# Deferred row normalisation split between ScalarE and VectorE, and the last attention chunk reordered

**Trace summary.** How to read it: one execution, slowest core, us unless ns; L and a number is a source line. 1 busy time by engine, 2 the same in 40 slices (tenths; PEclk the granted TensorE clock), 3 DMA queues, 4 the chain that set the end, 5 groups by cost and what they waited for, 6 DMA issues and landing times. The chain is left out here.

```text
span 1979.8 us, 26830 instructions
## 1 busy us (share of the span) xinstructions
PE 1791.8 (91%) x8625; PEld 1472.4 (74%) x8625; DVE 1305.1 (66%) x3316; ACT 693.4 (35%) x1200; POOL 706.9 (36%) x569
## 2 busy tenths in 40 slices
PE   7899999989899989999989898687999968889887
PEld 5678788878778878888867676566999956667665
DVE  5557675786686787686676787431688845556556
ACT  3244333334323333333333333233555532323221
POOL 2223210052141052141061152503777745433442
PEclk9999999999999999999999999889999988898898
DMA  5358965455645445655455663202899953222112
GB/s 196 126 214 330 350 242 198 149 194 209 245 161 185 167 171 201 222 199 179 166 192 198 222 217 128 66 22 95 293 323 318 320 179 92 82 71 82 61 46 76
DMA packets 139983, 355.78 MB, mean 180 GB/s; under 512 B 26582, under 2 KB 37718, under 8 KB 128344
## 3 DMA queue, kind: packets, MB, share of 16 engines
q1 hardware_dynamic: 101752, 309.33, 44.8%
q10 hardware_dynamic: 17632, 33.04, 4.7%
q0 software_dynamic: 20480, 11.94, 2.2%
HBM read 256.34 MB, written 153.09 MB: 207 GB/s over the span
## 5 line engine op out<-in xcount | busy, mean ns | idle before, releaser
L66 PE MATMUL a_q_ps<-a_wq,a_xq 128*128 128x512 f32 x512 | 203.2, 397 | 6.6 <-DMA a_wq<-wq_split 6.6
L1810 POOL DMA_INDIRECT s_got<-expert_rows,slot_all x128 | 136.6, 1067 | 185.8 <-DVE s_y L1916 127.6
L67 PE MATMUL a_q_ps<-a_wq,a_xq 128*128 128x512 f32 x512 | 202.8, 396 | 0.0
L68 PE MATMUL a_q_ps<-a_wq,a_xq 128*128 128x512 f32 x512 | 202.5, 396 | 0.0
L902 DVE SCALAR_TENSOR_TENSOR a_sq<-a_q_exp,a_sq 128x512 f32<-128x512 f32 x128 | 92.8, 725 | 154.6 <-ACT a_sq L693 153.5
L691 ACT ACTIVATE a_q_exp<-a_q_ps 128x512 f32<-128x512 f32 x128 | 76.7, 599 | 319.6 <-PE a_q_ps L68 278.2
L536 POOL TENSOR_TENSOR shared_weights<-a_raw,shared_weights 128x512 fp32r<-128x512 f32 x64 | 83.2, 1301 | 275.8 <-ACT shared_weights L673 275.4
L912 DVE SCALAR_TENSOR_TENSOR a_q_exp<-a_sq,a_ksum 128x128 f32<-128x128 f32 x512 | 178.5, 402 | 0.0
L927 DVE TENSOR_TENSOR a_st<-a_tr_ps,a_st 128x512 fp32r<-128x512 f32 x128 | 88.0, 688 | 104.7 <-ACT a_st L698 104.5
L519 POOL TENSOR_TENSOR a_rstd<-a_mv,a_power 128x1 f32<-128x1 f32 x32 | 17.7, 552 | 341.0 <-DVE a_mv L845 338.2
L562 POOL DMA_INDIRECT slot_rows<-a_x_norm,a_slot_of x112 | 119.3, 1065 | 48.8 <-issue 30.3
(11 more groups left out here) (304 smaller groups left out, 4994.8 us busy)
## 6 DMA issues: line engine op xcount, KB each, us to landing
a_wq<-wq_split SPq DMA_DIRECT2D x56, 1024.0 KB, 7.0
x_turned_split<-shared_weights SPq DMA_DIRECT2D x32, 512.0 KB, 2.6
a_xq<-x_turned_split SPq DMA_DIRECT2D x32, 512.0 KB, 5.3
slot_rows<-a_x_res SPq DMA_DIRECT2D x8, 2048.0 KB, 14.0
e_x_in<-slot_rows SPq DMA_DIRECT2D x32, 512.0 KB, 5.7
e_up<-in_up SPq DMA_DIRECT2D x32, 512.0 KB, 5.9
e_down<-in_down SPq DMA_DIRECT2D x32, 512.0 KB, 5.0
expert_rows<-e_y ACTq DMA_DIRECT2D x32, 512.0 KB, 6.2
```

The source lines that it names most:

```text
L66: pe.matmul(out, lhs[0], rhs[0], start=first, stop=False, skip_group_check=True)
L67: pe.matmul(out, lhs[0], rhs[1], start=False, stop=False, skip_group_check=True)
L68: return pe.matmul(out, lhs[1], rhs[0], start=False, stop=last, skip_group_check=True)
L1810: pool.indirect_dma_start(got[:, r, k, :], None, rows, bass.IndirectOffsetOnAxis(ap=slot_all[:, n, k:k + 1], axis=0), bounds_check=NSLOT - ...
```

**Starting point.**

- time, median of 3 runs: 1993.05 us (1984.40 to 1993.72)
- the profiled execution: time, span: 1981.63 us, 1979.8 us
- busy, share of the span: PE 91%, DVE 66%, POOL 36%, ACT 35%
- attention stage, to about: 1375 us
- last stage, from about: 1604 us
- mean granted TensorE clock: 0.95

**Computes.**

```python
x = hidden_states                                  # 4 x 1024 x 512, float32
x = x + layernorm(attention(layernorm(x)))         # linear attention, 16 heads of 128, 4 key heads, elu(.) + 1
n = layernorm(x)
# feed-forward on n: 32 experts of 256 slots, 4 chosen per token, and a shared part
logits = n @ gate_w.T
topk_idx, topk_w = route_tokens(sigmoid(logits), bias_corr)
h  = relu2(einsum('ecd,ehd->ech', xe, up_w))       # xe: rows of n, scattered to expert slots
ye = einsum('ech,edh->ecd', h, down_w)
routed = (ye[e_flat, pos] * topk_w).sum over 4     # rows gathered back, weighted, summed
shared = relu2(n @ shared_up_w.T) @ shared_down_w.T
x = x + layernorm(routed + shared)
```

**Patch.** In the last stage the jobs (finishing one tile) are taken one behind: where the statistics of tile n are computed, tile n-1 in job order is scaled and stored. The scale and shift go to ScalarE, as Identity with scale rstd and bias -mean x rstd; VectorE computes this bias (`offset`) and still adds the residual. ScalarE's two hidden intermediates, `relu` and `hid`, get two buffers each, as does the second one of the fill pieces (`sq`). On GpSimd the deviation of an old tile goes ahead of the gather.
For the last attention chunk, the residual add goes from GpSimd to VectorE, its input loads start earlier, the scatters of chunk 6 are spread otherwise (4, 4, 4, 4 instead of 4, 5, 4, 3), two of the turned tiles use another PSUM bank, the matmuls that count places come behind in the slot, and two slots swap with fills. The semaphores p_mid and d_z are renamed mid and a_z.

```diff
+LATE_SCATTERS = {(0, 1): (0, 4), (0, 3): (4, 8), (1, 3): (8, 12), (2, 0): (12, 16)}
...
             slot(NCH, 2, 3)
+            slot(NCH, 3, 0)
             fill(5)
-            slot(NCH, 3, 0)
-            fill(6)
             slot(NCH, 3, 1)
             slot(NCH, 3, 2)
+            fill(6)
...
-                    if g == 0 and e is not None:
+                    if g == 0 and e is not None and c < NCH:
...
+                if (c, g, t) == (NCH - 1, 3, 3):
+                    load_res(c, 0)
+                    load_res(c, 1)
...
-                if e1 is not None and (g, t) in ((1, 0), (1, 1)):
+                if e1 is not None and c < NCH and (g, t) in ((1, 0), (1, 1)):
...
+                    elif c == NCH:
+                        if (g, t) in LATE_SCATTERS:
+                            scatter(e2, *LATE_SCATTERS[g, t])
...
-                    keep_turned_norm(e1, 1, kb_ps)
+                    keep_turned_norm(e1, 1, ka_ps if c == NCH else kb_ps)
...
-                    act.wait_ge(d_fh, k)
+                    act.wait_ge(d_fh, max(k - 1, 0))
                     act.wait_ge(t_tr, LIVE)
-                    act.activation(sq[:, 0, :], q_exp[:, :], ACT.Square).then_inc(a_first, 1)
+                    act.activation(sq[:, k % 2, :], q_exp[:, :], ACT.Square).then_inc(a_first, 1)
                     act.wait_ge(a_first, 3 * k + 2)
                     act.wait_ge(t_fd, max(TPC * (k - 1), 0))
-                    act.activation(wq[:, k % 2, 0, :], sq[:, 0, :], ACT.Copy).then_inc(a_first, 1)
+                    act.activation(wq[:, k % 2, 0, :], sq[:, k % 2, :], ACT.Copy).then_inc(a_first, 1)
...
+            def residual(e, tiles):
+                for t in tiles:
+                    dve.wait_ge(in_res[t % 2], 16 * (2 * e + t // 2 + 1))
+                    dve.wait_ge(d_y, TPC * e + t + 1)
+                    dve.tensor_tensor(acc[:, t, :], acc[:, t, :], x_res[:, t % 2, :], ALU.add).then_inc(mid, 1)
...
                         normal_output(e1, (2, 3))
+                        if c == NCH:
+                            residual(e1, (0, 1))
                     if (g, t) == (1, 1):
+                        if c == NCH:
+                            residual(e1, (2, 3))
...
-                    if g == 0 and e2 is not None:
+                    if g == 0 and e2 is not None and c < NCH:
                         pe.wait_ge(d_kv, tiles)
                         places(e2)
-                    if g == 2 and e1 is not None:
+                    if g == 2 and e1 is not None and c < NCH:
                         pe.wait_ge(d_kv, tiles)
                         pe.wait_ge(a_xn, TPC * e1 + 1)
                         turn_norm(e1, 1, kb_ps)
+                    if g == 2 and c == NCH:
+                        turn_norm(e1, 1, ka_ps)
...
+                if (g, t) == (0, 0) and c >= NCH:
+                    places(e2)
...
-        relu, hid = sb("relu", [P, CH]), sb("hid", [P, CH])
+        relu, hid = sb("relu", [P, 2, CH]), sb("hid", [P, 2, CH])
...
+        shift = sb("shift", [P, 2])
...
+        jobs = {}
+        for c in range(NB):
+            for f in range(FB):
+                jobs[c, f] = [n for n in (finish_due(c, f), OLD_AT.get((c, f))) if n is not None]
...
+        def before_it(n):
+            return finishes[f_at[n] - 1] if f_at[n] > 0 else None
...
-                if finish_due(c, f) is not None:
-                    result(finish_due(c, f))
-                if (c, f) in OLD_AT:
-                    load_old(OLD_AT[c, f] + 2)
-                    result(OLD_AT[c, f])
+                for n in jobs[c, f]:
+                    if before_it(n) is not None:
+                        result(before_it(n))
+                        if old(before_it(n)):
+                            load_old(before_it(n) + 2)
...
+                    deviation(OLD_AT[c, f])
                     gather(g_at[OLD_AT[c, f]] + 2)
-                    deviation(OLD_AT[c, f])
...
+            def scaled(n):
+                i = f_at[n]
+                r = i % 2
+                act.wait_ge(d_shift, i + 1)
+                act.wait_ge(st_out[r], 16 * (i // 2))
+                act.activation(z[:, r, :], tile(n), ACT.Identity, bias=shift[:, r:r + 1],
+                               scale=rstd[:, r:r + 1]).then_inc(a_z, 1)
...
-                act.wait_ge(a_sq, k)
-                act.activation(relu[:, :], up_ps[f % 2][:, :], ACT.Relu).then_inc(a_relu, 1)
+                act.wait_ge(a_sq, max(k - 1, 0))
+                act.activation(relu[:, f % 2, :], up_ps[f % 2][:, :], ACT.Relu).then_inc(a_relu, 1)
                 act.wait_ge(a_relu, k + 1)
-                act.wait_ge(a_hid, k)
-                act.wait_ge(d_hid, k)
-                act.activation(hid[:, :], relu[:, :], ACT.Square).then_inc(a_sq, 1)
+                act.wait_ge(a_hid, max(k - 1, 0))
+                act.wait_ge(d_hid, max(k - 1, 0))
+                act.activation(hid[:, f % 2, :], relu[:, f % 2, :], ACT.Square).then_inc(a_sq, 1)
                 act.wait_ge(a_sq, k + 1)
                 if last(c) and f < KC:
                     act.wait_ge(t_up, c * FB)
                 else:
                     act.wait_ge(t_down, TPC * c * FB if last(c) else max(TPC * (k - 1), 0))
-                act.activation(split_hidden(c, f)[0], hid[:, :], ACT.Copy).then_inc(a_hid, 1)
+                act.activation(split_hidden(c, f)[0], hid[:, f % 2, :], ACT.Copy).then_inc(a_hid, 1)
                 if f % 2 == 0:
                     turned(c + 1, f // 2)
-            walk(before, slot, lambda: None)
+                for n in jobs[c, f]:
+                    if before_it(n) is not None:
+                        scaled(before_it(n))
+
+            def after():
+                scaled(before_it(NT - TPC - 1))
+                scaled(NT - TPC - 1)
+                for t in range(TPC):
+                    scaled(NT - TPC + t)
+            walk(before, slot, after)
...
+            def offset(n):
+                i = f_at[n]
+                r = i % 2
+                dve.wait_ge(p_rstd, i + 1)
+                dve.wait_ge(a_z, max(i - 1, 0))
+                dve.scalar_tensor_tensor(out=shift[:, r:r + 1], in0=mv[:, r, 0:1], scalar=-1.0, in1=rstd[:, r:r + 1],
+                                         op0=ALU.mult, op1=ALU.mult).then_inc(d_shift, 1)
+
             def finish(n):
                 i = f_at[n]
                 r = i % 2
-                dve.wait_ge(p_rstd, i + 1)
-                dve.wait_ge(st_out[r], 16 * (i // 2))
-                dve.tensor_scalar(z[:, r, :], tile(n), mv[:, r, 0:1], rstd[:, r:r + 1], ALU.subtract,
-                                  ALU.mult).then_inc(d_z, 1)
-                dve.wait_ge(d_z, i + 1)
+                dve.wait_ge(a_z, i + 1)
                 dve.wait_ge(in_x1[r], 16 * (i // 2 + 1))
                 dve.tensor_tensor(z[:, r, :], z[:, r, :], x_mid[:, r, :], ALU.add).then_inc(d_out, 1)
 
...
                 if f == 1 and c > 0:
                     for t in range(TPC):
                         close(c - 1, t)
-                if finish_due(c, f) is not None:
-                    statistics(finish_due(c, f))
-                    finish(finish_due(c, f))
-                if (c, f) in OLD_AT:
-                    add_rows(OLD_AT[c, f])
-                    statistics(OLD_AT[c, f])
-                    finish(OLD_AT[c, f])
+                for n in jobs[c, f]:
+                    if before_it(n) is not None:
+                        offset(before_it(n))
+                    if old(n):
+                        add_rows(n)
+                    statistics(n)
+                    if before_it(n) is not None:
+                        finish(before_it(n))
                 if f % 2 == 1:
                     add_rows((c + FIRST) * TPC + f // 2)
 
             def after():
+                offset(before_it(NT - TPC - 1))
                 statistics(NT - TPC - 1)
+                finish(before_it(NT - TPC - 1))
+                offset(NT - TPC - 1)
                 finish(NT - TPC - 1)
                 for t in range(TPC):
                     close(NB - 1, t)
                     statistics(NT - TPC + t)
+                    offset(NT - TPC + t)
                     finish(NT - TPC + t)
             walk(before, slot, after)
```

More of the change, by code:

```diff
@@ L200, in phase_attention @@
         p_rstd1, p_rstd2 = sem("p_rstd1"), sem("p_rstd2")
-        d_y, p_mid, d_norm = sem("d_y"), sem("p_mid"), sem("d_norm")
+        d_y, mid, d_norm = sem("d_y"), sem("mid"), sem("d_norm")
         t_xn, a_xn = sem("t_xn"), sem("a_xn")
@@ L374, in load_res @@
                     sp.wait_ge(st_zero, 16 * 2 * G)
-                sp.wait_ge(p_mid, max(TPC * e + t - 1, 0))
+                sp.wait_ge(mid, max(TPC * e + t - 1, 0))
                 sp.dma_start(x_res[:, t % 2, :], d["x"][e * TPC + t, :, :]).then_inc(in_res[t % 2], 16)
@@ L443, in slot @@
                     if g == 1 and e is not None:
-                        sp.wait_ge(p_mid, TPC * (e + 1))
```

(33 more changed lines are left out.)

**Outcome.** Change in run time: -4.9%.

| | before | after |
|---|---|---|
| time, median | 1993.38 us | 1892.74 us (1891.01 to 1895.90, 4 runs) |
| ratio, 95% interval | 1 | 0.9507 [0.9477, 0.9537] |
| span of the profiled execution | 1979.8 us | 1890.1 us |
| mean granted clock of TensorE | 0.95 | 0.969 |

The two medians are 100.6 us apart, the two profiled spans 89.7 us: the profiled execution before (1981.63 us) was quicker than each of the four timed ones. What follows compares the two traces.

A forecast was written before the change was run, and what follows sets the result against it. TensorE was to bind the last stage (48 slots of 24 matmuls, 267 us). The last stage's 70 us plus 12 us at the end of attention gave 82 at best, less a few for stalls and clock: 1915 us, 1892 to 1942.

The forecast's parts named there:

- That the wait for the deviation, and not the load of an engine, held the stage: Last stage: nothing saturated; DVE waits 125.3 us over 32 jobs for a deviation that takes GpSimd some 0.6 us.
- That finishing a job one job later makes its deviation ready in time: Last stage: finished one job later, a job has its deviation ready when asked for; the wait was 4.5 to 5.3 us.
- the old tile's wait of 5.3 us and the other tile's 4.5 us: Last stage: the wait in front of the scaling was put at 4.5 to 5.3 us.
- That moving 32 scalings to ScalarE and doubling its hidden buffers help: Last stage: 32 scalings of 0.55 us move from DVE to ScalarE, 70% idle, whose hidden buffers are doubled.
- The new stage by parts: Last stage built from 1612 us: parts from first chunk to tail, ending near 1907 instead of 1980, 70 us less.
- The few us that I took off the gain: Whole kernel: a few us off the best sum of 82 us, for stalls around old tiles and a clock under full.
- 1980 minus 1907: Last stage: end near 1907 us instead of 1980, stated as 70 us less.
- 1152 matmuls at 0.23 us: Last stage: TensorE's 48 slots of 24 matmuls at 0.23 us, stated as 267 us, should bind.
- 0.5 us on each of 48 slots: Last stage, slower case: 0.5 us more on each of 48 slots with the gain lost, stated as 2015 us.
- That the tail gains nothing: End of the kernel: the tail, 8 us in the built stage, itself gains nothing.
- The end of attention, 12 us: End of attention: TensorE idles 17.0 us; residual on DVE and fewer scatters ahead give back about 12 us.
- The strongest way to the other side: Last stage: ScalarE releases hidden blocks late, TensorE's clock falls further, 2015 us; slower by over 0.5% had chance 0.02.

**Why the prediction was right in direction and short in size.**

I had forecast 1915 us (1892 to 1942) from 1993; 1892.74 us were measured, at the low end of the range.

The main cause, stated outright: in the last stage VectorE stood still for 125.3 us, 3.9 us in each of 32 row tiles, for a 0.6 us reciprocal deviation that GpSimd had queued behind gathers of 5.2 us; after the change it stood still for 12.1 us, and TensorE, fed through VectorE, ran without a stop (idle 0.5 us of 180.1 in the middle four chunks, before 36.2 of 234.6). Two parts of the change did it. Deferring the jobs by one made 50.4 us: with each job back in its own slot the kernel took 1944.5 us, with jobs one behind 1894.1 us, VectorE scaling in both. Computing the deviation of the eight old tiles ahead of the next gathers made 36.7 us when put alone into the kernel before (1953.1 against 1989.8 us). The deferral was not tried without the new order. So the 50 us are what it adds to that order, and how much of the 37 us it would have made by itself stays open. The reordered end of attention makes the other 7 to 8 us.

Step by step:

- **That the wait for the deviation, and not the load of an engine, held the stage: right.** In the changed kernel three of the four middle chunks take 44.8 us each, 5.6 us a slot, which is 24 matmuls at 0.233 us: TensorE sets the pace.
- **That finishing a job one job later makes its deviation ready in time: right, but it was not the only remedy.** VectorE's wait went from 125.3 to 12.1 us. I gave all of the gain to the deferral and left GpSimd's new order out of the account: I read the old tile's wait of 5.3 us and the other tile's 4.5 us as one case. Three of the four old tiles of the first chunk waited 6.9 to 7.0 us, behind two rounds of gathers, and the new order alone took that chunk from 58.2 to 47.6 us.
- **That moving 32 scalings to ScalarE and doubling its hidden buffers help: wrong, though the sum didn't rest on them.** With VectorE scaling the kernel took 1894.1 us, with single buffers 1892.4 us, and doubled buffers alone in the kernel before took 1988.3 us against 1989.8. VectorE had room for the scalings: busy 141.7 us of 180 with them.
- **The new stage by parts: mis-sized on the slow side.** I put the first chunk at 49 us (measured 45.3), four chunks at 46 to 47 (45.0 each), the last up blocks at 30 (28.3), the down tiles at 22 (23.7), the tail at 8 (7.8). Together that is about 10 us too many. The few us that I took off the gain for stalls and a clock under full were hardly needed either: the clock was 1.00 through the four chunks, though 0.94 in the first and 0.95 from the down tiles on. The sums had slips of 2 to 3 us: 1980 minus 1907 is 73 and not 70, 1152 matmuls at 0.23 us are 265 us and not 267, and 0.5 us on each of 48 slots, added to 1993, gives 2017 and not 2015.
- **That the tail gains nothing: right, and it lost 1.5 us.** From the end of TensorE's last matmul to the end of the kernel it was 6.3 us before and 7.8 after. Here the way of a tile leads through ScalarE, and this costs: with ScalarE scaling the tail took 7.8 us in all three traces, with VectorE scaling 6.3 to 6.4 in all five. The down tiles ahead of the tail did gain, from 30.2 to 23.7 us. Before, TensorE had waited there: in the 5 us from 1948 us on it was busy 1.23 us, and the next 5 us ran at a granted clock of 0.52.
- **The end of attention, 12 us: about right.** From the logits of the chunk before to the last matmul of the fill pieces the traces show 10.3 us less (169.0 us before, 158.7 after). All eight traces give 169.0 to 174.0 us with the old end and 155.8 to 161.2 with the new one. In the whole time less of it shows: with the old end of attention put back the kernel took 1900.7 us, 7 to 8 us more than two kernels with the new end and the deferral that ran beside it.
- **The strongest way to the other side, that ScalarE would free its hidden blocks late and TensorE's clock fall: didn't happen.** ScalarE did stand still for 76.0 us ahead of its scalings, until VectorE had the bias, but TensorE waited only 3.3 us for low halves, and the granted clock of the middle chunks rose from 0.89 to 1.00.

The trace accounts for 83.7 us in the last stage and 6.0 us before it. Of the 22 us between the forecast and the measured time, about half is in these parts (89.7 us against some 78 forecast). The other 11 us, between the spans' difference and the medians', are no effect of the change that a trace shows: four executions of the kernel before ranged from 1984.4 to 1993.99 us, and its profiled one took 1981.63. On the chips of the experiments its medians were 1988.2 and 1989.8 us, by which the gain would be 95 to 97 us. That 10.3 us at the end of attention show as 6.0 comes from the code ahead of it, which ended 4.7 us later in the changed kernel's profile. Most of this is what unchanged code does: that point lay between 1202.9 and 1207.7 us in the four traces with the old end of attention, and between 1205.9 and 1211.0 us in the four with the new one. Whether the new end delays it by a part of this is not shown.

**What to carry to other kernels.**

When an engine waits long for a tiny result, look at what stands ahead of it in the producer's queue. Moving that one instruction ahead of bulk work gave 37 us of 1990 here; asking for the result one job later gave another 50 on top. Before buffers are doubled or work is moved between engines, ask whether the wait that this removes ends last: ScalarE's 112 us ahead of its square were only an echo of VectorE's wait, and relieving them alone gave 0.04%, which is nothing within the noise.

**What the runs showed of the hardware.**

- A stall costs TensorE twice. In the middle chunks 36.2 us of idle time came with 18.9 us of longer busy time for the same matmuls, at a granted clock of 0.89 against 1.00.
- At full clock a matmul of 128x512 in float32r, with a weight load of its own, starts every 0.233 us (5.6 us for 24). The Trainium skill (TensorE: Matmul & The Clock Gate, Wait — 56ns, not 53.3ns?) measured 215.7 ns from start to start for 512 columns at full clock; an estimate from its figure is 248 us for the stage's 1152 matmuls, where 0.233 us gives 268. Here the measurement decides.
- ScalarE's Identity with a scale and a bias per row took 0.816 us on a 128x512 tile, its Copy 0.633 us, and VectorE's subtract and multiply 0.546 us. The Trainium skill (ScalarE: Activation LUTs, What ACT_TABLE_LOAD costs) gives 186 ns, 0.833 ns per element and 93 ns per pointer operand: an estimate of 799 ns with two, which this trace bears out within 3%.
- Two means on GpSimd rose in the last stage of the changed kernel, for a reason that no run here isolates: an issue of a gather from 1067 to 1118 ns, its power from 576 to 732 ns. It cost little: VectorE waited 12.1 us in all for the power and 13.5 us for gathered rows.
- A step through one more engine lengthens a chain that nothing hides: the tail behind the last matmul took 7.8 us with the scaling on ScalarE and 6.3 us with it on VectorE.
